# Scatter split by batch, and batch 0 ahead of batch 1 through the second attention and the last stage, in a two-layer attention and mixture kernel

## The diff under test

The scatter of an expert adds only the four tiles of batch 0 in the loop over the experts; the y parts of all 8 experts are kept (in the region that held S), and the 96 matmuls for batch 1 come afterwards in three pieces (`scatter_late`), between the steps of batch 0's attention. All `keep_clock` calls of this part but two go. Batch 0 passes the second attention and its norm first; batch 1's attention ends beside the first chunks. Batch 1's norm goes from VectorE to ScalarE, and its transposition and router to chunk 4 of the last loop. The sigmoid becomes an exponential on ScalarE, then an addition and a reciprocal on VectorE; batch 1's exponential takes two loads of ScalarE's table inside the loop. Nine of ten router pieces of batch 0 stand in the loop. Chunks 2 and 7 use two PSUM banks of their own. The weighing and the down matmuls start at step 12 rather than 9, and two a step from step 14 rather than 20.

```diff
...
-LEAD = 9
-SECOND = 20
+LEAD = 12
+THIRD = (2, 7)
+ROUTE_1 = 10
+SECOND = 21
 BY_DVE = 29
-CATCH_UP = 20
+CATCH_UP = 14
...
-KEEP = {"start": 5, "context": 2, "softmax": 8, "search": 4, "ranks": 14, "x2": 2, "raw": 3, "exp1": 8, "exp2": 6, "keys": 3, "norm3": 9, "zhi": 3,
-        "norm4": 3, "silu": 8}
+KEEP = {"start": 5, "context": 2, "softmax": 8, "search": 4, "ranks": 14, "probs": 2, "norm3": 14, "zhi": 3}
...
-        yp = sb("yp", [P, 2, 3, P], BF16)
+        yp = part_of(0, E0 * 3 * P // 2, "p (e a d) -> p e a d", BF16, e=E0, a=3)
...
-        sg = part_of(NHU * W, 2 * W, "p (s q) -> p s q", s=2)
+        sg = sb("sg", [P, 2, W])
...
+        def gate_bank(n):
+
+            if n in THIRD:
+                return 4
+            return (n + 1) % 2 if THIRD[0] < n < THIRD[1] else n % 2
+
+        def up_bank(n):
+
+            return 5 if n in THIRD else 2 + gate_bank(n)
+
+        def last_user(n):
+
+            return max((m for m in range(n) if gate_bank(m) == gate_bank(n)), default=-1)
...
+                    ins = ln(TB * b, TB * b + TB, 5 + 2 * k + b)
+                    ins.then_inc(ln_rstd, 1)
+            g.tensor_scalar(nmr[:, TB:T], mv[:, TB:T, 0], -1.0, None, ALU.mult).then_inc(nmr_late, 1)
+            pool.wait_ge(ln_rstd, 8)
+            pool.wait_ge(nmr_late, 1)
+            g.tensor_tensor(nmr[:, TB:T], nmr[:, TB:T], rstd[:, TB:T], ALU.mult).then_inc(nmr_late, 1)
...
-            for b in range(B):
-                zcopy(b, 2)
...
+            def exps_1(b):
...
                 ins.then_inc(p1_ready, 1)
...
+            def probs_copy(b):
...
-            load_table(ACT.Sigmoid)
...
             def scores_copy(b):
+
                 act.wait_ge(rl_done, b + 1)
-                a.activation(sc[:, b], bank(7 - 2 * b, 0, TB * E1).rearrange("p (t e) -> p t e", t=TB), ACT.Sigmoid)\
-                 .then_inc(sig_ready, 1)
-
+                a.activation(sc[:, b], bank(7 - 2 * b, 0, TB * E1).rearrange("p (t e) -> p t e", t=TB), ACT.Exp,
+                             scale=-1.0).then_inc(sig_ready, 1)
+
+            def normalise_late():
+
+                act.wait_ge(nmr_late, 2)
+                for t in range(TB, T):
+                    a.activation(z[:, t, :], xs[:, t, :], ACT.Identity, bias=nmr[:, t:t + 1], scale=rstd[:, t:t + 1])\
+                     .then_inc(zn_ready, 1)
+
+            zcopy(0, 2)
+            exps_1(0)
+            probs_copy(0)
+            zcopy(1, 2)
+            exps_1(1)
             z_hi_copy(0)
             z_copy(0)
+            probs_copy(1)
             scores_copy(0)
-            act.wait_ge(zT_done, 9)
-            z_copy(1)
-            scores_copy(1)
             load_table(ACT.Silu)
...
             for n in range(len(weigh)):
                 if n == 3:
+                    normalise_late()
+                if n == 4:
+                    z_copy(1)
+                if n == 5:
+                    load_table(ACT.Exp, 1)
+                    scores_copy(1)
+                    load_table(ACT.Silu)
+                if n == 6:
                     z_hi_copy(1)
...
-                    a.activation(sg[:, n % 2, :], bank(n % 2), ACT.Silu).then_inc(sg_ready, 1)
+                    a.activation(sg[:, n % 2, :], bank(gate_bank(n)), ACT.Silu).then_inc(sg_ready, 1)
...
             def scatter(e):
+
                 pe.wait_ge(yp_ready, e + 1)
                 if e == 0:
                     pe.wait_ge(ST_ready, T)
-                for t in range(T):
+                for t in range(TB):
                     for part in range(3):
-                        ins = mm(bank(3 + t // 4, P * (t % 4), P), ST[:, t, e, :], yp[:, e % 2, part, :],
-                                 start=(e == 0 and part == 0 and t % 4 == 0), stop=(e == E0 - 1),
-                                 skip_group_check=True)
-                    if t % 4 == 3:
-                        ins.then_inc(sc_done, 1)
+                        ins = mm(bank(3, P * t, P), ST[:, t, e, :], yp[:, e, part, :],
+                                 start=(e == 0 and part == 0 and t == 0), stop=(e == E0 - 1), skip_group_check=True)
+                if e == E0 - 1:
+                    ins.then_inc(sc_done, 1)
+
+            def scatter_late(t0, t1):
+
+                for t in range(t0, t1):
+                    for e in range(E0):
+                        for part in range(3):
+                            ins = mm(bank(4, P * (t - TB), P), ST[:, t, e, :], yp[:, e, part, :],
+                                     start=(e == 0 and part == 0 and t == TB), stop=(e == E0 - 1), skip_group_check=True)
+                if t1 == T:
+                    ins.then_inc(sc_done, 1)

             expert_h(0)
             for e in range(E0):
@@ -1052,12 +1101,6 @@
                     scatter(e - 1)
             scatter(E0 - 1)
...
-
-            pe.wait_ge(l1m_ready, 1)
-            pe.wait_ge(l1v_ready, 1)
-            pe.wait_ge(pv_sum, 1)
-            keep_clock(KEEP["x2"], 6)
...
             def router(b):
                 pe.wait_ge(zT_ready, 8 + b)
+                if b == 1:
+                    pe.wait_ge(hu_ready, THIRD[0] + 1)
...
+            def trans_late():
+
+                pe.wait_ge(zn_ready, T + TB)
+                for t in range(TB, T):
+                    ins = tr(bank(6, P * (t - TB), P), z[:, t, :], ident[:])
+                ins.then_inc(zT_done, 1)
+
+            scatter_late(TB, TB + 1)
+            pe.wait_ge(l1m_ready, 1)
+            pe.wait_ge(l1v_ready, 1)
+            pe.wait_ge(pv_sum, 1)
             turn_x2(0)
-            keep_clock(KEEP["raw"], 6)
+            scatter_late(TB + 1, TB + 2)
             raw_scores(0)
+            scatter_late(TB + 2, T)
+            turn_probs(0)
+            keep_clock(KEEP["probs"], 6)
             turn_x2(1)
+            attend_1(0)
             raw_scores(1)
-            keep_clock(KEEP["exp1"], 6)
-            turn_probs(0)
-            keep_clock(KEEP["keys"], 6)
-            attend_1(0)
-            keep_clock(KEEP["exp2"], 6)
-            turn_probs(1)
-            keep_clock(KEEP["keys"], 6)
-            attend_1(1)
             keep_clock(KEEP["norm3"], 6)
             trans_half(0, 6, T + 4)
+            turn_probs(1)
...
-                if n >= 2:
-                    pe.wait_ge(sg_ready, n - 1)
-                by_parts(bank(n % 2), gate_hi, gate_lo, c, b).then_inc(g_done, 1)
-                if n >= 2:
-                    pe.wait_ge(hu_ready, n - 1)
-                by_parts(bank(2 + n % 2), up_hi, up_lo, c, b).then_inc(u1_done, 1)
+                if n == 2:
+                    pe.wait_ge(x3_ready, 2)
+                    pe.wait_ge(p1T_ready, 2)
+                if last_user(n) >= 0:
+                    pe.wait_ge(sg_ready, last_user(n) + 1)
+                by_parts(bank(gate_bank(n)), gate_hi, gate_lo, c, b).then_inc(g_done, 1)
+                if last_user(n) >= 0:
+                    pe.wait_ge(hu_ready, last_user(n) + 1)
+                if n == THIRD[1]:
+                    pe.wait_ge(sig_ready, 2)
+                by_parts(bank(up_bank(n)), up_hi, up_lo, c, b).then_inc(u1_done, 1)
...
+                else:
+                    pe.wait_ge(hu_ready, THIRD[1] + 1)
...
             first_high(bank(0), gate_hi, gate_lo)
             first_high(bank(2), up_hi, up_lo)
             router(0)
+            attend_1(1)
             pe.wait_ge(zlo_ready, 1)
             first_low(bank(0), gate_hi).then_inc(g_done, 1)
             first_low(bank(2), up_hi).then_inc(u1_done, 1)
-            keep_clock(KEEP["norm4"], 4)
-            trans_half(1, 6, T + 8)
             by_parts(bank(1), gate_hi, gate_lo, 1, 0).then_inc(g_done, 1)
-            router(1)
             by_parts(bank(3), up_hi, up_lo, 1, 0).then_inc(u1_done, 1)
-            keep_clock(KEEP["silu"], 4)
             for n in range(len(weigh)):
                 if n == SECOND:
                     weights(1)
+                if n == 4:
+                    trans_late()
                 if 2 <= n < B * CHS:
                     gate_up(n)
+                if n == 4:
+                    router(1)
...
-                s = e % 2
                 dve.wait_ge(y_done, e + 1)
                 link(v.tensor_tensor(y1[:], bank(7 * (e % 2), 128, P), b2s[:, e, :], ALU.add))
                 link(v.tensor_scalar(y2[:], y1[:], pv[:, e:e + 1], None, ALU.mult))
-                if e >= 2:
-                    dve.wait_ge(sc_done, 2 * (e - 1))
-                link(v.tensor_copy(yp[:, s, 0], y2[:]))
-                link(v.tensor_tensor(y3[:], y2[:], yp[:, s, 0], ALU.subtract))
-                link(v.tensor_copy(yp[:, s, 1], y3[:]))
-                v.tensor_tensor(yp[:, s, 2], y3[:], yp[:, s, 1], ALU.subtract).then_inc(yp_ready, 1)
+                link(v.tensor_copy(yp[:, e, 0], y2[:]))
+                link(v.tensor_tensor(y3[:], y2[:], yp[:, e, 0], ALU.subtract))
+                link(v.tensor_copy(yp[:, e, 1], y3[:]))
```

(70 more changed lines are left out.)

## The program it belongs to

```python
x = x + L0_xattn(ctx, layernorm(x), ...)     # 16 heads, 77 context keys
x = x + L0_ffn(layernorm(x), ...)            # 8 experts take the top 128 of all 1024 tokens each:
    out = (gelu(xin @ W1 + b1) @ W2 + b2) * route_vals
    final = zeros.at[routes].add(out)        # scatter back to the tokens
x = x + L1_xattn(layernorm(x), ctx, ...)     # one head: softmax((xWq+bq)(cWk+bk)^T) (cWv+bv)
x = x + L1_ffn(layernorm(x), ...)
    scores = sigmoid(x @ router_w.T)         # 32 experts, 4 groups; + bias, best 2 groups, top 4 of them
    w = 2.5 * scores[top4] / sum(scores[top4])
    y = sum_e w[e] * down[e](silu(x @ gate[e].T) * (x @ up[e].T)) + shared expert
```

## Baseline

| what | value |
|---|---|
| median of 3 runs | 258.26 us (258.11 to 258.5) |
| the profiled execution | 257.84 us, span 256.1 us |
| TensorE (PE) busy | 233.5 us, 91% |
| VectorE (DVE) busy | 184.2 us, 72% |
| ScalarE (ACT) busy | 119.6 us, 47% |
| GpSimd (POOL) busy | 106.4 us, 42% |
| granted clock, mean | 1.0 |
| chain of waits | PE 75%, DVE 16%, POOL 2%, issue 2%, DMA 2%, ACT 1% |

### Its profile

The page is one execution under the profiler, slowest core; times in us unless marked ns, Lnnn a source line. Parts: engine busy times, 40 slices in busy tenths (PEclk is TensorE's granted clock), DMA queues, the critical chain, the costliest instruction groups (busy, mean ns, idle before and its releaser), DMA issues.

```text
span 256.1 us, 4581 instructions
## 1 busy us (share of the span) xinstructions
PE 233.5 (91%) x1643; PEld 173.5 (68%) x1646; DVE 184.2 (72%) x566; ACT 119.6 (47%) x235; POOL 106.4 (42%) x118
## 2 busy tenths in 40 slices
PE   4799979999989566999799989999999999999994
PEld 1674668888887322566799966566777777777752
DVE  1789999899934888890445666688689966466574
ACT  2038574565444950154833415435554454644541
POOL 6250659968971000109700011202046647667720
PEclk9999999999999999999999999999999999999999
DMA  6704571000006900000000000000000000001001
GB/s 198 240 4 112 194 272 79 0 0 4 1 0 202 421 38 0 3 0 3 1 3 0 3 0 3 0 1 1 3 0 0 1 3 0 0 0 44 0 0 42
DMA packets 5355, 12.00 MB, mean 47 GB/s; under 512 B 565, under 2 KB 4181, under 8 KB 4693
## 3 DMA queue, kind: packets, MB, share of 16 engines
q1 hardware_dynamic: 5041, 10.66, 12.0%
q10 hardware_dynamic: 292, 1.05, 1.2%
HBM read 11.16 MB, written 0.52 MB: 46 GB/s over the span
## 4 chain that ended last, share of the span: by engine, by line
PE 75%; DVE 16%; POOL 2%; issue 2%; DMA 2%; ACT 1%; DVEq 0%; POOLq 0%
PE ps L1122 6%; PE ps L917 6%; PE ps L1124 6%; PE ps L1123 6%; PE ps L765 5%; PE ps L1040 4%; PE ps L1000 4%; PE ps L1170 3%; PE ps L904 3%; PE ps L1155 3%; PE ps L1167 3%; PE ps L1168 3%; PE ps L1031 3%; DVE cmp L1408 2%; PE ps L884 2%
## 5 line engine op out<-in xcount | busy, mean ns | idle before, releaser
L544 POOL TENSOR_TENSOR hw_lo<-hw,hw_hi 128x512 fp32r<-128x512 f32 x28 | 35.8, 1295 | 30.6 <-ACT hw_hi L741 30.6
L752 ACT ACTIVATE region<-ps 128x512 f32<-128x512 f32 x34 | 20.2, 597 | 34.7 <-PE ps L1124 34.6
L1627 DVE TENSOR_TENSOR hw<-region,ps 128x512 f32<-128x512 f32 x32 | 21.4, 686 | 16.6 <-PE ps L1155 13.6
L765 PE MATMUL ps<-ones 128*128 128x512 bf16 x113 | 29.7, 394 | 3.2 <-POOL ones L434 3.2
L1614 DVE TENSOR_TENSOR region<-region,ps 128x512 f32<-128x512 f32 x34 | 23.1, 682 | 3.6 <-PE ps L1124 2.3
L741 ACT ACTIVATE hw_hi<-hw 128x512 fp32r<-128x512 f32 x32 | 19.2, 624 | 1.8 <-DVE hw L1627 1.8
L917 PE MATMUL ps<-U,region 128*128 128x128 f32 x160 | 19.2, 275 | 0.2 <-ACT region L617 0.2
L498 POOL TENSOR_TENSOR region<-region,rc 128x1024 f32<-128x1024 f32 x8 | 15.3, 1917 | 9.4 <-DVE rc L1334 5.9
L917 PEld LDWEIGHTS ps<-U,region 128*128 128x128 f32 x160 | 18.6, 192 | 0.4 <-issue 0.4
L765 PEld LDWEIGHTS ps<-ones 128*128 128x128 bf16 x113 | 10.3, 100 | 12.3 <-POOL ones L434 3.2
L1167 PE MATMUL ps<-hw_hi,dn_lo 128*128 128x512 f32 x34 | 17.9, 526 | 0.0
(11 more groups left out here) (284 smaller groups left out, 580.5 us busy)
## 6 DMA issues: line engine op xcount, KB each, us to landing
w1s<-in_w_dram SPq DMA_DIRECT2D x1, 2048.0 KB, 8.4
w2s<-in_w_dram SPq DMA_DIRECT2D x1, 2048.0 KB, 12.9
dn<-in_down_dram SPq DMA_DIRECT2D x1, 1088.0 KB, 7.4
gs<-in_gate_dram SPq DMA_DIRECT2D x1, 1088.0 KB, 4.9
us<-in_up_dram SPq DMA_DIRECT2D x1, 1088.0 KB, 7.2
wk<-in_w_kv_dram ACTq DMA_DIRECT2D x1, 512.0 KB, 4.6
wqT<-in_wq_t_dram SPq DMA_DIRECT2D x1, 512.0 KB, 8.4
xs<-in_x_dram ACTq DMA_DIRECT2D x1, 512.0 KB, 8.1
```

The costliest lines, as they stand in the source:

```text
L544: g.tensor_tensor(hw_lo[:, n % 3, :], hidden(n), hw_hi[:, n % 3, :].bitcast(F32), ALU.subtract)\
L752: a.activation(sg[:, n % 2, :], bank(n % 2), ACT.Silu).then_inc(sg_ready, 1)
L765: mm(bank(b), ones16[:], ones16[:].unsqueeze(1).broadcast_to([P, 4, P]), start=True, stop=True)
L1627: v.tensor_tensor(hw[:, m % NHW, :], hu[:, n % NHU, :], bank(4 + m % 2), ALU.mult).then_inc(hw_ready, 1)
```

## Measured

The changed kernel took 256.03 us (median of 8 runs, 255.08 to 257.11), and the kernel before 257.95 us beside it (8 runs, 257.24 to 258.5). The profiled execution took 255.08 us, with a span of 253.3 us, against 257.84 and 256.1 us before; the granted clock was 0.997 over the span, and full until after the last matmul.

A forecast was written before the change was run, and what follows sets the result against it. It took a serial chain through all engines as the bound up to chunk 2, then a full TensorE with VectorE close behind; 258.26 - 5.9 + 1.7 + 1.4 = 255.5 us, 8 times in 10 between 253.0 and 258.2.

The forecast's parts named there:

- Half a scatter is 0.75 us, six of them stand ahead of the last expert: 4.5 us.: Expert loop before batch 0's sum: halving each 1.50 us scatter should bring that sum some 4.5 us before 149.00.
- The late scatter sticks out by about 1 us, so the first gate matmul comes 3.4 us earlier.: Batch 0's attention: of 6 us late scatter, most fits gaps; first gate matmul about 3.4 us before 165.88.
- 5.9 us gained at chunk 2.: Front up to chunk 2: total gain 5.9 us, as much of the 7.8 us from first gate to chunk 2 leaves.
- 1.7 us of moved TensorE work and 1.4 us of waits come back in the loop.: Last loop: batch 1's transposition and router return 1.7 us; VectorE's added work and ScalarE's table loads cost 1.4 us of TensorE waits.
- The tail stays.: End of the kernel: the tail should stay, since the schedule meets the old one by step 20.
- The sum.: Whole kernel: 258.26 - 5.9 + 1.7 + 1.4 = 255.5 us.
- The feared case: First twelve chunks: VectorE becomes the limit, returning all 4.2 us and more, for 259.0 us; slower by over 0.2%: 0.13.
- The constant matmuls.: Up to chunk 2: clock-keeping matmuls fill TensorE's gaps; 1.90 us of them lie between first gate and chunk 2.

## Looking back

### Why the prediction was right

The main cause: half of the first mixture's scatter left the path of batch 0, and batch 0 no longer waits for batch 1. The two work only together. With the scatter of both batches put back in the loop over the experts, and the rest of the change kept, the kernel took 258.9 us; with the split alone in the old order, 259.0; with both, 256.03, against 257.7 to 257.95 for the kernel before. The rest of the change was tried as one piece; that the order of the batches is what counts in it is read from the traces. The chain to the first expert chunks became 7.4 us shorter (7.1 counted from the first scatter), and the loop behind it gave 4.5 us back.

- **Half a scatter is 0.75 us, six of them stand ahead of the last expert: 4.5 us.** Right in kind, a little too high. Batch 0's sum starts 4.26 us earlier (144.74 for 149.00), 0.3 of which the profiled execution already had ahead of the change; the other 3.95 are about six times 0.67 us, by which a scatter became shorter from its start to the next matmul's (0.67 for 1.34). Putting the scatter back cost 3.5 us at every later point, counted from the first scatter.
- **The late scatter sticks out by about 1 us, so the first gate matmul comes 3.4 us earlier.** Too low: it came 5.04 us earlier, 4.7 counted from the first scatter. The late matmuls held batch 0 up by some 0.45 us only: VectorE takes up its scores 3.81 us earlier (148.77 for 152.58). This came back at the transposition of its probabilities, which is 4.34 us earlier (151.76 for 156.10), since in the kernel before it stood behind eight constant matmuls, 0.6 us after its input was ready. The term left out was VectorE's order: the norm of batch 0 used to stand behind batch 1's attention, 0.8 us after it could have started, and came 5.08 us earlier (158.29 for 163.37).
- **5.9 us gained at chunk 2.** Measured 7.39 us, or 7.1 counted from the first scatter: 1.2 us more, for the reason just given.
- **1.7 us of moved TensorE work and 1.4 us of waits come back in the loop.** Too low: 4.5 us came back. The moved matmuls took 0.42 us (171.38 to 171.80, the transposition) and 0.81 us (173.26 to 174.07, the router), 1.2 in all, and the waits made the rest: TensorE was idle for 3.4 us from chunk 2 to 20. The mis-sized term is the waits. The forecast charged them to VectorE and to ScalarE's loads; the largest, 2.1 us at chunk 4, is for batch 1's norm, which now comes off a chain through VectorE, GpSimd and ScalarE and which the forecast did not name. Three things share the waits, each tried by leaving it out: this norm (1.1 to 1.5 us of time), two table loads that hold the silu of chunk 5 (about 1.0 us), and VectorE's router work (about 1.1 us at a like clock). Taking one away brings part of the next one out, and they were not taken away together. The Trainium skill, ScalarE: Activation LUTs, section "What ACT_TABLE_LOAD costs", puts a switch at 1.28 us for the load and 1.38 us for a drain. The trace agrees with the load, but not with the sum: from the start of one load to the exponential behind it were 1.40 us (173.39 to 174.79), small activation included.
- **The tail stays.** Right: chunk 21's gate came 2.89 us earlier (208.29 for 211.18) and the end 2.8.
- **The sum.** 255.5 us was forecast and 256.03 measured; that they lie so close is luck in part. Two errors, 1.2 us at the front and 1.4 in the loop, cancel, and the lead of 0.3 us ahead of the change fills what is left: so the two traces differ by 2.8 us, as the terms gave. The medians differ by 1.9 us only. The forecast started from 258.26 us, where the kernel before took 257.95 beside the changed one; and the changed kernel's executions had granted clocks from 0.985 to 0.999: the three at 0.997 and more took 255.1 to 255.4 us, the one at 0.985 257.1.
- **The feared case, in which VectorE sets the pace of the first twelve chunks and takes all 4.2 us back.** VectorE did become nearly full (9.59 of 10.00 us around chunk 11), but TensorE's waits from chunk 2 to 20 came to 3.4 us, not to 4.2 and more, and chunk 2 was 7.4 us ahead, not 5.9.
- **The constant matmuls.** The forecast took them for filler, much of which leaves. They can leave as something else fills the gaps: taken out of the kernel before, with 14 rather than 9 left at the norm, they made it 3.8 us slower (261.5 us), with a granted clock of 0.50 from 154 to 167 us. Of the 4.0 us by which the transposition of batch 0 came late, 2.6 were these 14 in front of it.

### What to carry to other kernels

Work that both halves of a batch share can be split so that one half goes ahead, but it pays only if every engine's order lets that half pass: look for the place where the second half stands in front of the first in some queue. Price what is moved into a full loop by the chain that feeds it (here statistics, root, norm and transposition on four engines, for which TensorE waited 2.1 us), not by its busy time (0.42 us for the transposition). Useful matmuls that fall due later can fill TensorE's gaps in place of constant ones: with the late scatter there the granted clock stayed at 1.00 from 140 to 168 us.

### What was not expected of the hardware

- The reciprocal of 128x128 on VectorE took 0.95 us, where an addition of the same shape took 0.22 to 0.30 us. The sigmoid as an exponential, an addition and a reciprocal thus costs VectorE about 1.2 us for each batch. The Trainium skill, VectorE: DVE Perf Modes, section "First, the fixed hardware budget", says that the reciprocal is an iterative division with a repeat count of 8; the slower rate agrees with this, and no run here shows the count.
- Granted clock varied from execution to execution at the same program. In the traces of the kernel before with the split alone and of the changed kernel without its two table loads it fell to 0.50 at 35 to 39 us, in the first attention, which the change doesn't touch, behind a gap of TensorE at 32 to 34 us (0.40 of 2.00 us busy). The gap alone does not decide it: in the changed kernel with less work for VectorE, TensorE was busy for the same 0.40 us there, and the clock stayed at 1.00. Seven of 31 executions of the kernel before showed 0.992 or 0.993 and took 258.7 us in the median, against 257.6 for the others.
- With 2.4 us of VectorE's router work left out, the clock also fell in some executions: in the one that was traced behind the 2.1 us wait at chunk 4, to 0.50 for 174 to 178 us. Four of nine took 1.9 us longer (256.1 for 254.2 us) at a clock of 0.986. The work that was left out lies at chunks 10 and 11, behind the fall, and so can hardly have caused it by being absent. Whether the slower executions of the changed kernel come from the same place, or from the one at 35 us, stays open: none of them was traced.
